# Byte mask scaled and added in one VectorE instruction in the first attention, instead of a GpSimd conversion and a VectorE addition

### Which function is being tuned?

```python
att = jnp.einsum('bhqd,bhkd->bhqk', q, k) / jnp.sqrt(jnp.float32(D_K))
att = att * attention_weights                      # (2, 16, 1024, 77) float32
att = jnp.where(attention_mask, -jnp.inf, att)     # (2, 16, 1024, 77) bool
att = jax.nn.softmax(att, axis=-1)
out = jnp.einsum('bhqk,bhkd->bhqd', att, v)
...
return out @ Wo + bo
```

### What was edited?

The float copy of the mask, its two buffers and its semaphore are gone. VectorE reads the bytes, multiplies by 1e30 and adds the scores in one `scalar_tensor_tensor`; it waits for the mask's load itself. The part of `mk` that it reads depends on the tile, also in the loop, where it is computed from the loop's register.

```diff
-                    s["mask_made"] = sem(n + "mask_made")
...
-            if L.fside:
-                mf = [M(n + f"mf{i}", [P, HK]) for i in range(2)]
...
                         if g == 0:
-                            eng.wait_ge(s["mask_made"], T + 1)
+                            eng.wait_ge(s["masks_loaded"], 16 * (T // CT + 1))
                         eng.wait_ge(s["sc_freed"], 3 * (T0 + T) + g + 1)
-                        eng.tensor_tensor(sc[i][:, part], sc[i][:, part], mf[i][:, part], ALU.add).then_inc(s["sc_steps"], 1)
+                        scores = sc[i][:, part].rearrange("p (h k) -> p h k", k=S2)
+                        eng.scalar_tensor_tensor(out=scores, in0=of_tile(mk, T, h0, h1, CT), scalar=-L.mask_value, in1=scores,
+                                                 op0=ALU.mult, op1=ALU.add).then_inc(s["sc_steps"], 1)
...
-                    if L.fside and live(t, 2, NT):
-                        T, i = t - 2, u
-                        eng.wait_ge(s["masks_loaded"], 16 * (T // CT + 1))
-                        if has_before(T, 2):
-                            eng.wait_ge(s["sc_steps"], SC0 + NSC * (T - 1))
-                        eng.tensor_scalar(mf[i][:].rearrange("p (h k) -> p h k", k=S2), of_tile(mk, T, 0, H, CT), -L.mask_value, 1.0, ALU.mult, ALU.mult).then_inc(s["mask_made"], 1)
```

### What did one profiled run look like?

One profiled execution on the slowest core, in us unless ns is written; L12 is line 12 of the kernel. 1 busy time (PEld: TensorE's weight loads), 2 busy tenths in 40 slices (PEclk: granted clock), 3 DMA queues, 4 the chain that ended last, 5 costly groups with the idle time before them and its releaser, 6 DMA issues. The chain is left out here.

```text
span 1599.9 us, 23186 instructions
## 1 busy us (share of the span) xinstructions
PE 1422.5 (89%) x7864; PEld 1083.7 (68%) x7864; DVE 1056.7 (66%) x2384; ACT 846.4 (53%) x1562; POOL 375.1 (23%) x310
## 2 busy tenths in 40 slices
PE   6999968999998999787979899999999996899975
PEld 5777857888877898675336555565566785788842
DVE  4688866765675777623565766654765747799966
ACT  1566643222222665322987986785795111464575
POOL 1344444223222556310010000000000001366610
PEclk9999979999999999988999999999999999999988
DMA  8343120000000200130000000000000001000001
GB/s 259 125 116 79 32 106 1 1 1 0 0 0 1 78 0 0 65 126 0 1 0 1 1 1 1 1 1 1 1 1 1 1 1 57 1 1 1 1 1 52
DMA packets 33404, 44.62 MB, mean 28 GB/s; under 512 B 11779, under 2 KB 29317, under 8 KB 30758
## 3 DMA queue, kind: packets, MB, share of 16 engines
q1 hardware_dynamic: 33318, 43.51, 8.2%
HBM read 41.41 MB, written 2.10 MB: 27 GB/s over the span
## 5 line engine op out<-in xcount | busy, mean ns | idle before, releaser
L2028 ACT ACTIVATE a_ring<-a_fT,a_txt 128x512 f32<-128x512 f32 x306 | 194.2, 710 | 17.7 <-PE psum L1931 17.7
L1931 PE MATMUL psum<-a_ring,a_wide 128*32 128x512 f32 x1232 | 155.0, 606 | 8.9 <-ACT a_ring L2021 6.4
L2211 DVE TENSOR_SCALAR a_ring<-a_fT,a_txt 128x512 f32<-128x512 f32 x310 | 128.6, 481 | 50.4 <-PE psum L1931 50.2
L1115 POOL TENSOR_TENSOR a_pr<-a_pr,a_rs 128x1232 f32<-128x1232 f32 x48 | 108.1, 2252 | 207.3 <-DVE a_rs L851 207.3
L2021 ACT ACTIVATE a_ring<-a_ring 128x2048 f32<-128x2048 f32 (+1 forms) x80 | 146.5, 1849 | 18.4 <-DVE a_ring L2211 18.3
L2077 POOL TENSOR_TENSOR rstd<-ve,mhalf 128x4 f32<-128x4 f32 x12 | 12.7, 1057 | 548.4 <-DVE ve L2166 548.4
L1980 PE MATMUL psum<-f_wd,m_h 128*128 128x256 f32 x512 | 123.6, 385 | 7.2 <-DVE x L2291 7.1
L281 PE MATMUL psum<-a_A,a_lnT 128*128 (+2 forms) x288 | 113.7, 395 | 10.3 <-DVE a_lnT_lo L902 8.4
L1980 PEld LDWEIGHTS psum<-f_wd,m_h 128*128 128x128 f32 x512 | 97.4, 192 | 24.0 <-issue 8.4
L1003 ACT ACTIVATE a_pT<-psum 128x512 fp32r<-128x512 f32 (+1 forms) x144 | 65.1, 487 | 91.7 <-PE psum L756 91.3
L281 PE MATMUL psum<-a_VO,a_pT 128*128 128x256 f32 (+1 forms) x320 | 96.7, 302 | 15.6 <-DVE a_pT_lo L836 14.5
(11 more groups left out here) (329 smaller groups left out, 3711.5 us busy)
## 6 DMA issues: line engine op xcount, KB each, us to landing
a_fs<-in_fside SPq DMA_DIRECT2D x8, 1232.0 KB, 7.2
a_mk<-in_mask SPq DMA_DIRECT2D x4, 616.0 KB, 8.6
a_wk<-in_a_Wk SPq DMA_DIRECT2D x2, 1024.0 KB, 4.8
a_wv<-in_a_Wv SPq DMA_DIRECT2D x2, 1024.0 KB, 7.1
a_wqT<-in_a_WqT SPq DMA_DIRECT2D x2, 1024.0 KB, 9.1
a_wo<-in_a_Wo SPq DMA_DIRECT2D x2, 1024.0 KB, 10.8
x<-in_x SPq DMA_DIRECT2D x2, 1024.0 KB, 13.2
f_wg<-in_f_wg SPq DMA_DIRECT2D x1, 2048.0 KB, 8.5
```

The costliest lines, as they stand in the source:

```text
L1115: eng.tensor_tensor(v, v, rs[:, i, :].unsqueeze(2).broadcast_to([P, H, S2]), ALU.mult).then_inc(s["probs_done"], 1)
L1931: ins = eng.matmul(bank(RHO)[32 * q:32 * q + 32], wide[:, e, 31 - r:63 - r], ring[i % RING][:, q, :], start=k == 0, stop=r == last and e = ...
L2028: ins = eng.activation(to[:, q, :], fT[c % 2][:, e, :], ACT.Tanh, bias=txt[:, e, col:col + 1])
L2211: ins = eng.tensor_scalar(ring[i % RING][:, q, :], fT[c % 2][:, e, :], txt[:, e, col:col + 1], None, ALU.add)
```

### What were the times without the change?

| | us |
|---|---|
| median of 3 runs | 1603.37 |
| the profiled execution's own time | 1602.08 |
| its span in the trace | 1599.9 |
| TensorE busy | 1422.5 (89%) |
| VectorE busy | 1056.7 (66%) |
| ScalarE busy | 846.4 (53%) |
| GpSimd busy | 375.1 (23%) |
| last VectorE instruction of the first attention's tiles ends | 223.66 |

### What was expected?

VectorE and ScalarE were taken to alternate on the first attention's path, GpSimd's work otherwise off it. 1603.4 - 4.2 (collision) + 1.8 (address work) = 1601.0 us; predicted 1601.3 us, range 1597.5 to 1606.5.

### Did it help?

New time over old: 1.0031, so close to no change.

The changed kernel takes 1608.91 us, the median of 20 runs (1602.54 to 1611.91); the kernel before took 1603.26 us in the 20 runs beside it (1596.54 to 1606.38). The ratio is 1.0031, with a 95% interval of 1.002 to 1.0042: slower by 5.0 us, 3.2 to 6.7. The forecast was 1601.3 us with a range up to 1606.5.

What follows compares the result with a forecast made beforehand.

Steps and rivals of the forecast that it cites:

- the size of the address work: First attention's loop, VectorE: mask address and wait cost 0.18 us on the first bank alone, about 10 tiles, 1.8 us back.
- The way to the other side: First attention's loop: all three banks expose address work, 3 x 10 x 0.25 = 7.5 us added, 1606.7 us; slower by over 0.3%: 0.12.
- The collision: First attention: second bank's mask addition beside GpSimd's conversion takes 0.95 us, alone 0.64; removal saves 0.30 us on 14 tiles, 4.2 us.
- The instruction's own cost: VectorE's new scalar_tensor_tensor in the first attention costs what the addition did, an estimated 0.64 us for 462 columns.

### Why was the prediction wrong?

**The main cause.** In the loop of the first attention, VectorE's queue has to compute the mask's place and its wait from the tile number, and that stands on the path: it costs 0.73 us a tile, 7.3 us in ten tiles (105.31 us as changed, 98.06 us with the mask read at a fixed place and a constant wait). Freed of GpSimd's conversion, the same tiles had gained 3.5 us (101.54 before, 98.06 with the fixed place). The sum is +3.8 us, and that is what the trace shows: 101.54 to 105.31. The three tiles that are written out ahead of the loop gain about 0.7 us together, since there the second bank's mask takes 0.64 and not 0.95 us: from the first product with the factors to the third sum it is 29.4 us in the three traces without the conversion, and 29.8 us in one and 30.1 to 30.2 us in four with it. So the first attention's part of the change is about 3.8 - 0.7 = 3.1 of the measured 5.0 us. The forecast counted the first attention alone and put everything behind it at nothing; the other 1.9 us are spoken of below.

**The step that failed: the size of the address work.** The forecast put 0.18 us on the first bank alone, 1.8 us in ten tiles, after the idleness seen ahead of the product with the factors. Measured: the first bank's mask starts 0.46 us later against the instruction ahead of it, the masks of the other two banks 0.09 us later each, and in every second tile about 0.12 us lies ahead of the statistics of the tile's result. That is 0.70 of the 0.73 us. The idle time before these instructions, over the loop's stretch, is 2.1 us before the change and 8.6 us after. The first bank pays most because the work ahead of it is short: 104 ns for the wait and then 258 ns for the address cannot hide beside a 0.15 us instruction. For the other banks the address is one step of 40 ns, but it does not hide beside the 0.63 us product ahead of the mask either: its record holds the wait for that product, and it starts only 39 ns behind the product's end. All this adds to the address work of the product with the factors, which is addressed in the same way. The Trainium skill, "Perfetto Trace Analysis", section "DVE / Act Engine Instruction", says that the sequencer hands an instruction to a wait queue and goes on decoding. The trace agrees for a register step that waits for nothing: the 53 ns step for the first minimum's wait starts at 165.592, 24 ns behind the start of the mask of 642 ns ahead of it. The 40 ns address step, with a wait of its own, did not run ahead.

**The way to the other side was named, and it came.** "All three banks expose it", that is, each bank's mask stands idle for its address, 0.25 us each and 7.5 us in all, was the forecast's strongest way to slower. By its sum that gives 1606.7 us, just above the range it then stated. Its price was right to 0.2 us (7.3); its chance was not. The price was partly luck, as it was made of three equal parts of 0.25 us and the measured ones are 0.46, 0.09 and 0.09. The trace of the kernel before could have warned: its loop tiles took 10.04 and 10.26 us, its last written-out tiles 9.55. With all of VectorE's tiles written out, without a loop, but the conversion kept, a tile takes 9.85 us; so half of that difference was the collision, and the other 0.30 us was register work that the loop already paid. The change put three more addressed operands and a division in a wait into it.

**The collision was read rightly, and its gain was partly taken away by the other term.** A mask beside GpSimd's conversion takes 0.94 to 0.95 us, else 0.64; with VectorE's tiles written out, the change brings 0.31 us a tile (9.85 to 9.54). The forecast had 0.30, but on 14 tiles; the trace before shows the slow mask in 13, so that its own sum is 3.9 and not 4.2 us. The measured gain, with the address work out of the way, is 3.5 us in the loop and about 0.7 us ahead of it. The Trainium skill, "SBUF — State Buffer", section "Who interferes with whom", says that a VectorE instruction with two SBUF inputs contends with a GpSimd instruction that reads SBUF; the traces agree, the fused form included, which still waits 1.62 us at GpSimd's product. But the two terms are not independent: with the conversion put back into the changed kernel, unread, the ten tiles take 105.30 us against 105.31, since the later masks no longer meet it. Added to the slow version, the gain is zero in the loop.

**The instruction's own cost was forecast rightly**: 641 ns for 462 byte columns scaled and added, estimated 0.64 us.

**What is left, about 1.9 us, lies behind the tiles, and is not settled.** By the changed kernel's interval (3.2 to 6.7 us), 3.1 us alone is slightly too little. In the two profiled executions the spans differ by 8.0 us, but VectorE's next stage starts only 1.2 us later (224.00 and 225.24 us). Three things are in that: the first product with the factors comes 0.8 us earlier after the change, the stretch from there to the last tile's sum is 3.4 us longer, and the last tiles' output, where TensorE sets the pace and nothing is edited, is 1.3 us shorter. That last one goes with the granted clock. It lies between two additions to x, at 209.58 and 216.78 us before (7.20 us) and at 212.15 and 218.02 us after (5.87 us); with the conversion put back it took 4.19 us. TensorE had idled 2.65 to 2.66 us ahead of it in all three. The windows view gives busy time and number of instructions of each engine, in the order TensorE's matmuls, its weight loads, VectorE, ScalarE and GpSimd, and then TensorE's granted clock. That stretch before, after, and with the conversion put back:

```profile
209.60:216.80 7.20, 7.20 (x24) 5.78 (x23) 0.78 (x4) 0.44 (x2) 2.25 (x1) 0.62 0.01 2
...
212.20:218.00 5.80, 5.80 (x22) 4.74 (x22) 0.74 (x3) 0.44 (x2) 2.25 (x1) 0.71 0.02 4
...
212.60:216.80 4.20, 4.20 (x24) 3.64 (x23) 0.80 (x4) 0.44 (x2) 2.25 (x1) 1.00 0.01 4
```

The other 6.8 us of the spans' difference lie in the stages behind. Two places in them. Before, a pause at 716 us and the stretch behind it, and the stretch behind a pause at 1252 us:

```profile
716.00:718.70 2.70, 0.16 (x1) 0.00 (x0) 1.54 (x5) 0.69 (x1) 1.02 (x1) 1.00 0.00 0
718.80:725.00 6.20, 6.20 (x32) 5.34 (x33) 0.00 (x0) 2.53 (x4) 0.00 (x0) 1.00 0.01 3
...
1254.30:1262.00 7.70, 7.70 (x37) 6.51 (x38) 2.46 (x5) 1.88 (x3) 0.00 (x0) 1.00 0.01 2
```

And the same three after:

```profile
717.20:719.80 2.60, 0.05 (x1) 0.00 (x1) 1.42 (x5) 0.69 (x1) 1.01 (x1) 1.00 0.00 0
719.90:726.10 6.20, 6.20 (x25) 5.13 (x26) 0.00 (x0) 1.70 (x3) 0.00 (x0) 0.72 0.01 3
...
1258.10:1265.80 7.70, 7.70 (x24) 6.30 (x25) 2.60 (x5) 0.60 (x1) 0.00 (x0) 0.63 0.01 2
```

At 716 us TensorE makes the same pause of 2.55 us, and once keeps 2.4 GHz behind it, once spends part of the stretch at 1.2 GHz, with 25 matmuls in 6.2 us instead of 32. The change edits nothing there, and the fall does not belong to it: the kernel before with a short delay behind the first attention shows it too, behind the same pause (25 matmuls, 0.72), in an execution of 1602.45 us. Over all runs of one kernel the time follows the clock: the five fastest of the changed kernel's 20 runs (1602.5 to 1603.1 us) have 0.959 to 0.960, the other fifteen (from 1606.2 us) 0.952 to 0.958.

Whether a later start of these stages makes the falls more frequent was tried with the kernel before and a bare delay behind the first attention: 1.1 us of delay gave 1.1 us, with an unchanged clock; 2.4 us gave 5.5 us (2.4 to 8.7) and a lower clock (0.9568 against 0.9583). So a delay alone can come out as large as this change did, with nothing else altered. The other kernels point the same way. The first column below is the first attention's own part from the traces (the ten tiles, the 0.7 us ahead of them where the conversion's collision is gone, the delay), the second the measured change of the whole, both against the kernel before, in us.

| | first attention | whole |
|---|---|---|
| the change | +3.1 | +5.0 |
| the change, with the conversion put back | +3.8 | +6.6 |
| the change, with the mask at a fixed place | -4.2 | -5.3 |
| the change, written out | -6.8 | -7.7 |
| the kernel before, written out | -3.0 | -4.8 |
| the kernel before, short delay | +1.1 | +1.1 |
| the kernel before, long delay | +2.4 | +5.5 |

All but one moved further than their first attention did, the longer ones up and the shorter ones down, by 0.9 to 3.1 us. In each single row that is about within the interval, so this is a hint that the later stages answer to when they start, and no proof; by what, stays open.

### What carries over to other kernels?

Before moving an operand's address into a loop, ask who computes its address, and what the engine executes just ahead of it: a static buffer that another engine fills is free of address work for its reader, and an operand picked by division and remainder of the tile number is not. Compare a loop tile with a written-out tile of the same stage; their difference (here 9.85 against 10.15 us, on the path) is the loop's register work, and it tells what one more addressed operand may cost. A gain from two engines no longer meeting holds only while both start when they did; put the two terms of a sum in time order before adding them.

### What did the runs show of the hardware that was not expected?

Register operations on VectorE's queue are not small beside its instructions: the address of one operand with a computed buffer and column took 256 to 262 ns in its ten records, and the computed wait 102 to 108 ns, against 642 ns for the instruction that they serve. In the loop of the first attention, the records of these operations add up to 15.7 us after the change and to 11.4 us before, for ten tiles of about 10 us. A register step whose record holds a wait started only when what it waited for had ended: one of 40 ns put the mask 0.12 us behind the product's end, where a mask at a fixed place starts 0.04 us behind it.

TensorE's granted clock fell at different places in executions of almost the same work. Behind a pause of 2.65 us the output of the last tiles took 7.20, 5.87 or 4.19 us in three traces, at mean granted clocks of 0.62, 0.71 and 1.00.
